# Attention scores at small distances from squares of sums, in the first four chunks

## The diff under test

For the first four chunks (NEAR = 2, 4, 4, 4 distances) the scores at the smallest distances no longer come from VectorE. For keys a and b of two heads, a.b = |a + b|^2 / 2 - |a|^2 / 2 - |b|^2 / 2; at distance 0 it is |a|^2. TensorE adds the transposed keys to themselves shifted by r heads (a matmul with the sum of two shifted identities), ScalarE squares, and TensorE sums the squares over a head into PSUM, to which it adds the halves of the norms. ScalarE copies the result into SF. VectorE does the other distances. A few constants are made at the start. The first three turns, which then hold no slot, have an order of their own: the first slot moves from place 20 to place 27, in the fourth turn. In chunks 1 to 3 the choice of the experts stands behind the taking off of the maximum, and normalising stands ahead of placing. The rank matmuls move from place 4 to place 3 in the turns after the fourth.

```diff
@@ -54,6 +54,9 @@
     DEMOD_EPS, LN_EPS = 1e-8, 1e-12
     SCALE = 1.0 / math.sqrt(D)
     NOWHERE = 1.0
+    NEAR = [2, 4, 4, 4] + [0] * (C - 4)
+    EARLY = 3
+    FARTHEST = max(NEAR)
     FAR = 65536.0
@@ -73,7 +76,7 @@
 
     slot_at, q = {}, 0
     for n in range(K):
-        q = max(q, (chunk_of(release[n]) + 2) * PLACES + START)
+        q = max(q, (chunk_of(release[n]) + 2) * PLACES + START, EARLY * PLACES + START - 1)
         slot_at[q] = n
         q += 1
...
+        pS = pY[:, 0:J * FARTHEST * H].rearrange("p (j r h) -> p j r h", j=J, r=FARTHEST)
...
+        def squares(c):
+
+            return sum(NEAR[0:c])
...
@@ -431,14 +443,39 @@
                     A.copy(kk[:, c % 2], tiles(pX).unsqueeze(2).broadcast_to([128, J, 2, F])
                            ).then_inc(s["kk_ready"], 1)
 
+                def turned(a, b):
+
+                    whole = SF[:, :, :, :, :]
+                    return bass.AP(tensor=whole.tensor, offset=whole.offset + (H + 1 - b) * H + b - 1,
+                                   ap=[list(whole.ap[0]), [2 * H * H, J], [H, H], [H - 1, b - a]])
+
                 def mirror(c):
+                    a, b = max(1, NEAR[c]), H - R + 1
                     act.wait_ge(s["s_ready"], c + 1)
-                    A.copy(SF[:, :, 1, :, 1:H - R + 1], SF[:, :, 0, :, 1:H - R + 1]).then_inc(s["dup_ready"], 1)
+                    A.copy(SF[:, :, 1, :, a:b], SF[:, :, 0, :, a:b]).then_inc(s["dup_ready"], 1)
                     act.wait_ge(s["dup_ready"], c + 1)
-                    whole = SF[:, :, :, :, :]
-                    turned = bass.AP(tensor=whole.tensor, offset=whole.offset + R * H + H - R,
-                                     ap=[list(whole.ap[0]), [2 * H * H, J], [H, H], [H - 1, H - R]])
-                    A.copy(SF[:, :, 0, :, R:H], turned).then_inc(s["sf_ready"], 1)
+                    A.copy(SF[:, :, 0, :, H + 1 - b:H + 1 - a], turned(a, b)).then_inc(s["sf_ready"], 1)
+
+                def square_keys(c):
+                    act.wait_ge(s["kT_ready"], c + 1)
+                    if c:
+                        act.wait_ge(s["sq_used"], squares(c))
+                    A.activation(h[:, 0], kT[:, :, :], ACT.Square).then_inc(s["sq_ready"], 1)
+
+                def square_sum(c, r):
+                    act.wait_ge(s["sum2_ps"], squares(c) - c + r)
+                    if r >= 2:
+                        act.wait_ge(s["sq_used"], squares(c) + r - 1)
+                    A.activation(h[:, r % 2], tiles(pH[r % 2]), ACT.Square).then_inc(s["sq_ready"], 1)
+
+                def near_scores(c):
+                    n = NEAR[c]
+                    act.wait_ge(s["sq_used"], squares(c) + n)
+                    A.copy(SF[:, :, 0, :, 0:n], pS[:, :, 0:n].rearrange("p j r h -> p j h r"))
+                    A.copy(SF[:, :, 1, :, 1:n], pS[:, :, 1:n].rearrange("p j r h -> p j h r")
+                           ).then_inc(s["near_dup"], 1)
+                    act.wait_ge(s["near_dup"], c + 1)
+                    A.copy(SF[:, :, 0, :, H + 1 - n:H], turned(1, n)).then_inc(s["near_ready"], 1)
 
                 def exponent(c):
                     act.wait_ge(s["dif_ready"], c + 1)
@@ -502,12 +539,36 @@
                 A.activation(dtmp[:, :, :], dsum[:, :, :], ACT.Sqrt).then_inc(s["std_ready"], 1)
                 act.wait_ge(s["demod_ready"], 1)
                 demod_keys(0)
+                square_keys(0)
+                keys(0)
+                for m in range(1, NEAR[0]):
+                    square_sum(0, m)
+                near_scores(0)
                 style_tokens(1)
-                keys(0)
                 load_tokens(2)
                 act.wait_ge(s["const1"], 1)
 
-                for c in range(C + 1):
+                for c in range(EARLY):
+                    if c:
+                        style_output(c - 1, J - 1)
+                        demod_output(c - 1)
+                    load_tokens(c + 3)
+                    mirror(c)
+                    demod_keys(c + 1)
+                    exponent(c)
+                    if c:
+                        outputs(c - 1)
+                        route(c - 1)
+                    square_keys(c + 1)
+                    keys(c + 1)
+                    for m in range(1, NEAR[c + 1]):
+                        square_sum(c + 1, m)
+                    near_scores(c + 1)
+                    for j in range(J - 1):
+                        style_output(c, j)
+                    style_tokens(c + 2)
+
+                for c in range(EARLY, C + 1):
                     if c:
                         style_output(c - 1, J - 1)
                     places(c, 0, 1)
@@ -521,11 +582,13 @@
                     if c < C:
                         mirror(c)
                     places(c, 2, 3)
-                    if c:
+                    if c > EARLY:
                         route(c - 1)
                     places(c, 3, 4)
                     if c < C:
                         exponent(c)
+                    if c == EARLY:
+                        route(c - 1)
                     places(c, 4, 6)
                     if c + 1 < C:
-                    return bass.AP(tensor=whole.tensor, offset=kk[:, half, j0].offset,
+                    return bass.AP(tensor=whole.tensor, offset=kk[:, half, j0].offset + r0 * D,
                                    ap=[list(whole.ap[0]), [2 * F, nj], [D, dist], [1, F]])
 
                 def scores(c):
 
                     dve.wait_ge(s["kk_ready"], c + 1)
-                    link(V.tensor_tensor(out=prod[:, :, :, :], in0=tiles(pX).unsqueeze(2).broadcast_to([128, J, R, F]),
-                                         in1=window(c % 2, 0, J, R), op=ALU.mult))
-                    V.tensor_reduce(out=SF[:, :, 0, :, 0:R].rearrange("p j h s -> p j s h"),
-                                    in_=prod[:, :, :, :].rearrange("p j r (h d) -> p j r h d", d=D), axis=AX.X,
+                    n = NEAR[c]
+                    link(V.tensor_tensor(out=prod[:, :, n:R], in0=tiles(pX).unsqueeze(2).broadcast_to([128, J, R - n, F]),
+                                         in1=window(c % 2, 0, J, R - n, n), op=ALU.mult))
...
+                def near_constants():
+
+                    dve.wait_ge(s["const1"], 1)
+                    for n in range(1, FARTHEST):
+                        V.tensor_tensor(out=shifted[:, n - 1], in0=ident, in1=idents[:, D * n:D * n + F], op=ALU.add)
+                    link(V.tensor_reduce(out=head_of[:, :], in_=idents[:, :].rearrange("p (h d) -> p h d", d=D),
+                                         axis=AX.X, op=ALU.add))
+                    V.tensor_copy(norms[:, 0], head_of[:, 0:H])
+                    V.tensor_scalar(out=halves[:, :], in0=head_of[:, 0:H], scalar1=0.5, scalar2=None, op0=ALU.mult)
+                    link(V.tensor_scalar(out=minus[:, :], in0=head_of[:, :], scalar1=-0.5, scalar2=None, op0=ALU.mult))
+                    for n in range(1, FARTHEST):
+                        last = V.tensor_tensor(out=norms[:, n], in0=minus[:, 0:H], in1=minus[:, n:n + H], op=ALU.add)
+                    last.then_inc(s["near_set"], 1)
+
                 def less_max(c):
                     dve.wait_ge(s["sf_ready"], c + 1)
+                    if NEAR[c]:
+                        dve.wait_ge(s["near_ready"], c + 1)
                     link(V.tensor_reduce(out=mx[:, :, :], in_=SF[:, :, 0], axis=AX.X, op=ALU.max))
                     V.tensor_tensor(out=SF[:, :, 0], in0=SF[:, :, 0],
...
@@ -796,17 +876,22 @@
 
                 for c in range(C):
                     if c == 0:
+                        near_constants()
                         split_biases()
                     scores(c)
-                    if c:
+                    if c > EARLY:
                         choose(c - 1)
                     less_max(c)
+                    if 0 < c <= EARLY:
+                        choose(c - 1)
+                        normalise(c)
                     if c:
                         place(c - 1)
                         weigh(c - 1)
                         complete(c - 1)
                         list_slots(c - 1)
-                    normalise(c)
+                    if c == 0 or c > EARLY:
+                        normalise(c)
                     for j in range(J):
                         attend(c, j)
                 choose(C - 1)
...
+                def near_sum(c, r):
+                    if r >= 3:
+                        pe.wait_ge(s["sq_ready"], squares(c) + r - 1)
+                    PE.matmul(pH[r % 2][:, :], shifted[:, r - 1], kT[:, :, :].rearrange("p j n -> p (j n)"),
+                              start=True, stop=True).then_inc(s["sum2_ps"], 1)
+
+                def near_norm(c):
+                    if c:
+                        pe.wait_ge(s["near_dup"], c)
+                    pe.wait_ge(s["sq_ready"], squares(c) + 1)
+                    for j in range(J):
```

(75 more changed lines are left out.)

## The program it belongs to

```python
kx = modulated_linear(x, s, k_aff_w, k_aff_b, k_w, k_b).reshape(B, N, H, D)   # B 32, N 128, H 16, D 8
q = k = v = kx
scores = jnp.einsum('bnhd,bnjd->bnhj', q, k) / math.sqrt(D)
out = jnp.einsum('bnhj,bnjd->bnhd', jax.nn.softmax(scores, axis=-1), v).reshape(B, N, F)
out = modulated_linear(out, s, o_aff_w, o_aff_b, o_w, o_b)
...
z = out + x
z = (z - mu) * jax.lax.rsqrt(var + LN_EPS) * ln_w + ln_b
```

## Baseline

| what | value |
|---|---|
| median time of 3 runs | 358.24 us (356.93 to 359.7) |
| the profiled execution's own time | 356.81 us |
| its span | 355.0 us |
| mean granted TensorE clock | 0.905 |
| busy: TensorE, VectorE, ScalarE, GpSimd | 262.4, 273.6, 220.5, 166.2 us |
| chain that ended last: TensorE, VectorE, ScalarE | 39%, 31%, 11% of the span |
| score product, 8 of them | 39.6 us |
| score reduction, 8 of them | 39.6 us |
| weighing of the values, 32 | 71.2 us |

### Its profile

One profiled execution on the slowest core, in us unless ns is written; L12 is line 12 of the kernel. 1 busy time (PEld: TensorE's weight loads), 2 busy tenths in 40 slices (PEclk: granted clock), 3 DMA queues, 4 the chain that ended last, 5 costly groups with the idle time before them and its releaser, 6 DMA issues.

```text
span 355.0 us, 7151 instructions
## 1 busy us (share of the span) xinstructions
PE 262.4 (74%) x2028; PEld 236.1 (66%) x2028; DVE 273.6 (77%) x484; ACT 220.5 (62%) x649; POOL 166.2 (47%) x168
## 2 busy tenths in 40 slices
PE   3222932856775898899799889879999799959900
PEld 2002820944754798798699879769998799958600
DVE  2688999999999999999899899988169000039796
ACT  3433243055347859968986994994687377744791
POOL 6000005803821873784587378368657745423500
PEclk9999975695596999999999999999999899996975
DMA  6999998020147228416624731841684776895215
GB/s 222 402 422 416 414 417 371 30 70 15 37 112 204 73 79 228 127 39 155 183 70 120 192 92 48 215 127 51 166 209 152 199 198 171 206 343 203 65 59 177
DMA packets 35215, 62.86 MB, mean 177 GB/s; under 512 B 5389, under 2 KB 18911, under 8 KB 34923
## 3 DMA queue, kind: packets, MB, share of 16 engines
q1 hardware_dynamic: 29851, 52.11, 46.5%
q0 software_dynamic: 4320, 8.47, 6.8%
q10 hardware_dynamic: 1008, 1.84, 1.6%
HBM read 34.33 MB, written 28.52 MB: 177 GB/s over the span
## 4 chain that ended last, share of the span: by engine, by line
PE 39%; DVE 31%; ACT 11%; issue 8%; DMA 7%; SPq 2%; POOL 2%; ACTq 0%; POOLq 0%
PE pH L910 11%; PE pY L924 10%; DVE av L629 8%; DVE prod L593 6%; PE pO L855 5%; PE pZ L855 5%; DVE SF L595 4%; DMA yd<-fill,xg 3%; DMA xg<-xs 2%; ACT h L478 2%; PE pG L828 2%; DVE av L781 2%; ACT pair L445 1%; ACT L478 1%; ACT L445 1%
## 5 line engine op out<-in xcount | busy, mean ns | idle before, releaser
L359 POOL DMA_INDIRECT xs<-zrow,row_x x64 | 89.5, 1398 | 96.7 <-DVE zrow L660 78.1
L365 POOL DMA_INDIRECT yd<-fill,xg x71 | 71.0, 1000 | 73.6 <-ACT fill L486 34.1
L924 PE MATMUL pY<-w2T,h 128*128 x568 | 78.4, 283 | 8.4 <-ACT fill L486 5.5
L924 PEld LDWEIGHTS pY<-w2T,h 128*128 128x128 f32 x568 | 71.5, 198 | 11.1 <-issue 11.1
L478 ACT ACTIVATE h<-pH,w1b 128x128 f32<-128x128 f32 x224 | 64.5, 380 | 16.9 <-PE pH L910 16.9
L629 DVE TENSOR_TENSOR av<-pair 128x2048 f32<-128x2048 f32 x32 | 71.2, 2284 | 0.3
L910 PE MATMUL pH<-xgT,w1b 128*128 128x128 f32 x448 | 64.7, 291 | 1.9 <-issue 1.8
L910 PEld LDWEIGHTS pH<-xgT,w1b 128*128 128x128 f32 x448 | 58.2, 203 | 5.8 <-issue 5.4
L855 PE MATMUL pO<-ident,av 128*128 128x128 f32 x256 | 35.8, 301 | 8.4 <-DVE av L629 8.4
L593 DVE TENSOR_TENSOR prod<-pX,pair 128x4608 f32<-128x4608 f32 x8 | 39.6, 4948 | 2.8 <-ACT pair L431 2.8
L595 DVE TENSOR_REDUCE SF<-prod 128x576 f32<-128x4608 f32 x8 | 39.6, 4954 | 0.3
(11 more groups left out here) (154 smaller groups left out, 377.8 us busy)
## 6 DMA issues: line engine op xcount, KB each, us to landing
xs<-fill SPq DMA_DIRECT2D x21, 780.0 KB, 13.3
w1b<-in_w1s_dram SPq DMA_DIRECT2D x56, 258.0 KB, 2.9
xg<-xs SPq DMA_DIRECT2D x71, 65.0 KB, 2.4
av<-yd SPq DMA_DIRECT2D x8, 512.0 KB, 7.2
prod<-in_w1s_dram SPq DMA_DIRECT2D x8, 258.0 KB, 3.0
w2T<-in_w2t_dram SPq DMA_DIRECT2D x1, 2048.0 KB, 24.9
xall<-in_x_dram SPq DMA_DIRECT2D x1, 2048.0 KB, 28.8
out_dram<-av SPq DMA_DIRECT2D x8, 256.0 KB, 2.2
```

Source lines behind the costliest of these rows:

```text
L359: GP.indirect_dma_start(xs, index, zrow[:, c * J + j, t, :], None).then_inc(scattered[c], 16)
L365: GP.indirect_dma_start(yd, index, yb[:, n % NY, :], None, bounds_check=C * 128 * J * TOP - 1, oob_is_err=False).then_inc(y_out[n % NY], 16)
L924: PE.matmul(py, h[:, u, q], w[:, bass.ds(expert * (Q * F) + q * F, F)], start=q == 0, stop=False)
```

## On the chip

The edit saved 0.96% of the run time.

The changed kernel takes 355.5 us (median of 17 runs, 351.26 to 361.65), the kernel before 358.24 us (median of 17). The ratio is 0.9904, with a 95% interval of 0.9875 to 0.9933: a gain of 3.4 us, between 2.4 and 4.5 us. The profiled execution took 354.78 us with a span of 353.0 us. The forecast was 349.6 us, a gain of 8.6 us. (Disturbed runs are left out of the ratio, not of the medians.)

A forecast was written before the change was run, and what follows sets the result against it. VectorE was taken to set the pace up to the fourth chunk, TensorE to be fuller from its middle. Gain 15.4 - 4.8 - 1 - 1 = 8.6 us, so 358.2 becomes 349.6 us, between 344 and 356.

The forecast's parts named there:

- 15.4 us of VectorE work: First four chunks: product and reduction shortened, 2.2 us in the first and 4.4 us in each of the next three.
- the choice of experts that no longer hides the mirror copies: Chunks after the first: routing's choice moves behind the maximum, exposing a 1.60 us wait in three chunks, 4.8 us lost.
- late gathers: ScalarE's output work ahead of the mirror: gathers of varying length can hold the mirror up, 1 us lost in all.
- Second and third chunk: VectorE's product and reduction cut to 5/9, saving 4.4 us per chunk, against a 1.60 us mirror-copy wait in each.
- the two allowances of 1 us: Deductions of 1 us for gathers holding up the mirror and 1 us for the first slot moving into the fourth turn.
- All of it lies on VectorE's path: First four chunks: the whole 15.4 us cut from product and reduction was claimed to be on VectorE's path.
- some tenths: ScalarE's output work ahead of the mirror: gathers can delay the mirror by this much, counted as 1 us in all.
- The first slot, 1 us forecast: Fourth turn: the first slot moves into it, counted as a loss of 1 us.
- so nothing is lost there: Behind the maximum: routing's choice in its new place fills the exponential's wait, at no cost.
- Squares and sums: TensorE and ScalarE: squares, sums and shifted matmuls run while both engines have room, counted as nothing.
- the fuller engine, 22.5 us of 25: From the middle of the fourth chunk: TensorE, at granted clock 1.00, was taken as fuller than VectorE.
- What is won earlier shifts that phase forward: From the middle of the fourth chunk: time won earlier moves the later, TensorE-fuller phase forward.

## Review

### Why the prediction was right about the sign and wrong about the size

The kernel took 355.5 us where 349.6 us was forecast: near the upper end of the range of 344 to 356, with a gain of 3.4 us by the paired ratio in place of 8.6 us. The ratio of 0.9904 lies at the border of "faster by over 1%", to which the forecast gave 0.80, and of "within 1%", which had 0.13.

**The main cause.** The change takes 14.9 us of work off VectorE. 4.3 us of it, in the fourth chunk, buys nothing, since in the fourth turn VectorE is no longer the limit. In the changed kernel it waits 4.73 us for ScalarE's mirror copies, which stand in program order behind the copy of the third chunk's outputs, and 2.11 us for the exponential, which stands behind the first slot's hidden layer. The lead at the start of the attention product was 7.12 us in the third chunk and 4.32 us in the fourth. With the fourth chunk's whole score work put back on VectorE, 4.3 us of it, that start moved by 1.06 us only. The lead of 4.32 us is 4.3 us short of the forecast gain of 8.6 us, and the fourth turn alone came out 5.6 us below its forecast.

**The forecast was a gain of 8.6 us:** 15.4 us of VectorE work, less 4.8 us for the choice of experts that no longer hides the mirror copies, less 1 us for late gathers, less 1 us for the first slot. By steps, as leads at the attention product:

- First chunk: 2.2 us forecast, 1.36 us measured. On ScalarE the exponential and its table load now stand behind the demodulation of the next keys, and VectorE waits 2.21 us for it in place of 1.12 us.
- Second and third chunk: 4.4 us less 1.6 us each forecast (2.8 us), before the allowance for gathers; 2.62 and 3.14 us measured. This step held: the bare wait for the mirror copies came out at 1.02 us, since they also copy less, and in the second chunk 0.55 us went to a wait for the ranks.
- Fourth chunk: 2.8 us forecast, ahead of the two allowances of 1 us; minus 2.80 us measured. **This is the step that failed**: "All of it lies on VectorE's path" was taken for a turn in which the output copy was done 1.03 us before the reduction. Taking 4.3 us off one side of a join whose other side has 1 us of slack can bring 1 us. ScalarE's output work ahead of the mirror copies was put down at "some tenths"; the wait of 4.73 us was 3.1 us above the 1.60 us that had been counted.
- The first slot, 1 us forecast: it lies ahead of the exponential and brings 2.11 us of wait. The forecast also had the choice of the experts fill the exponential's wait, "so nothing is lost there": that held in the second and third chunk, and in this turn 2.11 us were left beside it. A table load each way is part of it, 1.28 us in the trace, and the slot's first eight hidden matmuls took 2.04 us, at a granted clock of 0.63 from 99 to 107 us, where later ones take 1.06 us. The Trainium skill, "ScalarE: Activation LUTs", section "What ACT_TABLE_LOAD costs", has about 1283 ns for the load alone; the trace agrees.
- Squares and sums, "nothing": right. With all of them left out the fourth attention starts 0.22 us earlier (113.77 against 113.99 us), and the time relative to the kernel before was 1.0007 (on a chip where the changed kernel was not run), with no gain.
- TensorE as "the fuller engine, 22.5 us of 25" from the middle of the fourth chunk on: misread. In that window, 135 to 160 us of the kernel before, VectorE was busy for 23.88 us and TensorE for 22.46 us. No term of the sum rests on it, and the chain that ended last does run mostly over TensorE and ScalarE there.
- "What is won earlier shifts that phase forward": right for three turns. The lead at the output projection was 4.30 us for the fourth chunk and 4.27 us for the seventh. In the eighth turn it fell to 2.71 us, as TensorE's granted clock averaged 0.57 in 234 to 238 us, where the kernel before had 1.00. The stretch from the seventh to the eighth projection took 31.24 us in place of 29.68 us. The Trainium skill, "TensorE: Matmul & The Clock Gate", section "What's actually happening", says that the gate passes half the pulses or all, by how busy TensorE has lately been. The trace shows these two levels and two waits of TensorE ahead of the fall, 1.06 and 1.19 us (busy 1.61 of the 4 us from 230 to 234 us). But the kernel before has waits of 0.91 and 1.19 us at the same point of its work (busy 1.77 of the 4 us from 234 to 238 us) and no fall.

**What was settled.** The fourth turn's cause is shown from both sides in the traces. With mirror copies and exponential put ahead of what held them, the attention product of the fourth chunk started 4.84 us earlier. Of these, 2.34 us reached the output projection: TensorE, with the slots and gathers of that turn, was busy without a gap from 107 to 127 us. With the exponential alone put ahead, the start came 2.73 us earlier and the projection stayed at 127.44 us (127.37 us in the changed kernel). In both, TensorE had first waited for the picks, 3.53 and 6.19 us, since the same edit put the rank matmuls ahead of the slot; how much would arrive without that price is not shown.

**What stays open.** How much of the earlier start in the fourth turn reaches the end. The medians of the kernel with both put ahead and of the one without squares, on one chip, are 4.4 us apart, which is more than the 2.34 us at the projection; neither was timed beside the changed kernel. Then, why the clock falls in the eighth turn: the stretch took 30.95 us or more in all seven traces with the change or parts of it, and 29.68 us in the single trace of the kernel before. The place of the rank matmuls is not the cause, since with them put back the stretch took 31.23 us. Nor is it shown that the kernel before never has it. The last 0.7 us, between a lead of 2.71 us at the eighth projection and one of 2.0 us in the span, lies behind the eighth projection and was not looked into; that part took between 102.4 and 106.2 us in the eight traces, so 0.7 us there says little.

### What to carry to other kernels

Before counting work taken off a busy engine, find the join behind it and read how long before it the other side was ready: that slack, here 1.03 us, is all that a cut can bring until the other side moves too. An engine with one program order carries waits from one chain into another: look at what stands ahead of the releasing instruction, not only at its own inputs. Where only some turns get a new order, count the first turn in the old order by itself.

### What the runs showed of the hardware that was not expected

TensorE's granted clock dropped to the lower level for some microseconds in each of the seven traces with the change or parts of it. The fall began between 230 and 237 us after the start, and the clock was back by 241 us. Where it fell, the stretch from the seventh to the eighth projection took 1.3 to 2.7 us longer than in the kernel before. Yet TensorE was about as busy in both kernels from 200 to 250 us (45.27 us of 50 in the changed kernel, 45.29 us in the kernel before). In the early turns the clock varied between runs of one kernel: 1.00 against 0.83 in 30 to 40 us. With it a set of gathers spread over 3.21 us in place of 1.94 us, and the second attention came 1.9 us later.
